# Edge counts by matmul: residue words, two banks per ScalarE move, halved sorts and row sums by additions

## What was changed

In the lists: the 16 places of a batch are packed into four words, each of which gives its four places as its remainders by 16, 17, 19 and 21; the two counts of cleared banks share a fifth word, and a line's seven counts for ScalarE share four words. In the tally: TensorE's sequencer loads five words per batch and takes a remainder per matmul; ScalarE moves and clears two neighbouring banks at a time (seven moves per line, one of them of a single unit); each move's part of the line is stored by its own transfer, seven per line; the row sums are kept per move and added once at the end by VectorE. In the sort: the last two strides of each column sort, and all strides across, run half by half of the columns, and the transposes follow the halves. In `stage_mean_in`: the strided reduction becomes seven additions of whole blocks.

```diff
+MODULI = (16, 17, 19, 21)
+PERIOD = 16 * 17 * 19 * 21
+UNIT_OF = [PERIOD // m * pow(PERIOD // m, -1, m) for m in MODULI]
+PACK = 1 << 10
...
+                def last_within():
+
+                    for q in range(2):
+                        exchange(*apart_half(key[:, 1, :], q, 2), *apart_half(key[:, 0, :], q, 2))
+                        exchange(*apart_half(key[:, 0, :], q, 1), *apart_half(key[:, 1, :], q, 1))
+                        dve.sem_inc(lanes_sorted, 1)
...
-                    if m == 1:
-                        dve.sem_inc(across_sorted, 2)
-                    for i in range(1, m):
-                        d = 1 << (m - 1 - i)
-                        was, now = turned[:, (i - 1) % 2, :], turned[:, i % 2, :]
-                        if i < m - 1:
-                            exchange(*apart(now, d), *apart(was, d))
-                        else:
-                            for q in range(2):
-                                exchange(*apart_half(now, q, d), *apart_half(was, q, d))
-                                dve.sem_inc(across_sorted, 1)
+                        cols = slice(q * COLS // 2, (q + 1) * COLS // 2)
+                        for i in range(1, m):
+                            d = 1 << (m - 1 - i)
+                            exchange(*apart(turned[:, i % 2, cols], d), *apart(turned[:, (i - 1) % 2, cols], d))
+                        dve.sem_inc(across_sorted, 1)
                     for q in range(2):
                         dve.wait_ge(side_ready, 4 * (m - 1) + q + 3)
-                        old, new = half(pB[:, :], q), half(key[:, 0, :], q)
-                        exchange(new[:, 0, :], new[:, 1, :], old[:, 0, :], side[:, q, :])
+                        new = half(key[:, 0, :], q)
+                        exchange(new[:, 0, :], new[:, 1, :], pB[:, q * COLS // 2:q * COLS // 2 + COLS // 4], side[:, q, :])
                     at = 0
                     s = COLS // 4
-                    while s > 1:
+                    while s > 2:
                         exchange(*apart(key[:, 1 - at, :], s), *apart(key[:, at, :], s))
                         at = 1 - at
                         s //= 2
-                    assert at == 1
-                    for cols in (slice(0, COLS // 2), slice(COLS // 2, COLS)):
-                        exchange(*apart(key[:, 0, cols], 1), *apart(key[:, 1, cols], 1))
-                        dve.sem_inc(lanes_sorted, 1)
+                    assert at == 0
+                    last_within()
...
-                        for b in range(q * BLKS // 2, (q + 1) * BLKS // 2):
-                            last = nc.tensor.transpose(pT[:, b * P:(b + 1) * P], key[:, 0, b * P:(b + 1) * P], k.ident[:, :])
+                        for b in mine(q):
+                            last = nc.tensor.transpose(at(pT, b), key[:, 0, b * P:(b + 1) * P], k.ident[:, :])
                         last.then_inc(across_in, 1)
                     for q in range(2):
                         pe.wait_ge(across_sorted, 2 * (m - 1) + q + 1)
-                        for b in (b for b in range(BLKS) if b // (BLKS // 4) % 2 == q):
-                            last = nc.tensor.transpose(pB[:, b * P:(b + 1) * P], turned[:, (m - 1) % 2, b * P:(b + 1) * P],
-                                                       k.ident[:, :])
+                        for b in mine(q):
+                            last = nc.tensor.transpose(at(pB, b), at(turned[:, (m - 1) % 2, :], b), k.ident[:, :])
...
-                    now = brow[:, 0:BATCHES * BATCH].rearrange("p (n s) -> p n s", s=BATCH)
-                    ts(k.slots[:, :, 0:BATCH], now, 15, 8, ALU.bitwise_and, ALU.logical_shift_left)
-                    pair = k.slots[:, :, BATCH:BATCH + 2]
-                    step(ts(pair, now.rearrange("p n (h s) -> p n h s", h=2)[:, :, :, 0], 1, None,
-                            ALU.logical_shift_right))
-                    step(ts(pair, pair, float(AHEAD + 1), None, ALU.add))
+                    rows = brow[:, 0:BATCHES * BATCH]
+                    step(ts(place[:, :], rows, 15, None, ALU.bitwise_and))
+                    each = place[:, :].rearrange("p (n j) -> p n j", j=4)
+                    step(ts(whole[:, :], each[:, :, 0], float(UNIT_OF[0]), None, ALU.mult))
+                    for j in range(1, 4):
+                        step(stt(whole[:, :], each[:, :, j], float(UNIT_OF[j]), whole[:, :], ALU.mult, ALU.add))
+                    step(nc.vector.tensor_copy(k.slots[:, :, 0:4], whole[:, :].rearrange("p (n j) -> p n j", j=4)))
+                    firsts = rows.rearrange("p (n h s) -> p n h s", h=2, s=BATCH // 2)[:, :, :, 0]
+                    step(ts(pair[:, :, :], firsts, 1, None, ALU.logical_shift_right))
+                    step(stt(pair[:, :, 0], pair[:, :, 1], float(PACK), pair[:, :, 0], ALU.mult, ALU.add))
+                    step(ts(k.slots[:, :, 4], pair[:, :, 0], float((AHEAD + 1) * (PACK + 1)), None, ALU.add))
...
+                    by_line = erow[:, :].rearrange("p (b u) -> p b u", u=UNITS)
+                    step(ts(both[:, 0::2, 0:6], by_line[:, 0::2, 1:12:2], 2, None, ALU.logical_shift_right))
+                    step(ts(both[:, 0::2, 6:7], by_line[:, 0::2, 12:13], 2, None, ALU.logical_shift_right))
+                    step(ts(both[:, 1::2, 0:7], by_line[:, 1::2, 0:13:2], 2, None, ALU.logical_shift_right))
+                    step(nc.vector.tensor_copy(both[:, :, 7:8], both[:, :, 6:7]))
+                    step(stt(k.ends[:, :, :], both[:, :, 1::2], float(PACK), both[:, :, 0::2], ALU.mult, ALU.add))
...
+        EVEN = [(u, 2) for u in range(0, UNITS - 1, 2)] + [(UNITS - 1, 1)]
+        ODD = [(0, 1)] + [(u, 2) for u in range(1, UNITS, 2)]
...
-                    sp.wait_ge(taken, UNITS * i + UNITS)
-                    sp.dma_start(by_block[:, i, :, :], line[:, par, 0:NSLAB, :]).then_inc(line_out[par], 16)
+                    for j, (unit, n) in enumerate(ODD if par else EVEN):
+                        tiles = slice(2 * unit, min(2 * (unit + n), NSLAB))
+                        sp.wait_ge(taken, MOVES * i + j + 1)
+                        sp.dma_start(by_block[:, i, tiles, :], line[:, par, tiles, :]).then_inc(line_out[par], 16)
...
-                dve.wait_ge(summed, NB)
+                dve.wait_ge(taken, MOVES * NB)
+                step(nc.vector.tensor_reduce(k.deg[:, 0, :], parts[:, :, :], axis=AX.X, op=ALU.add))
...
-                    _, until = load(k.ends[0:1, i, 0:UNITS], engines=[act.engine], min_val=1, max_val=BATCHES * BATCH)
+                    _, ends = load(k.ends[0:1, i, :], engines=[act.engine], min_val=0, max_val=PACK * PACK - 1,
+                                   skip_runtime_bounds_check_because="two counts of ten bits")
                     if not isinstance(i, int) or i >= 2:
-                        act.wait_ge(line_out[par], 16 * t)
-                    for u in range(UNITS):
-                        n = 2 if u < UNITS - 1 else 1
-                        act.wait_ge(stepped, until[u])
-                        nc.scalar.activation(line[:, par, 2 * u:2 * u + n, :].rearrange("p a n -> p (a n)"),
-                                             acc[:, (first + u) % 8, 0:n * SW], ACT.Relu,
-                                             accum_out=parts[:, par, u:u + 1]).then_inc(taken, 1)
-                        act.wait_ge(taken, UNITS * i + u + 1)
-                        nc.scalar.copy(acc[:, (first + u) % 8, 0:n * SW], nought[:, 0:n * SW]).then_inc(cleared, 1)
-                    act.wait_ge(taken, UNITS * i + UNITS)
-                    nc.scalar.activation(junk[:, par, :], parts[:, par, :], ACT.Relu,
-                                         accum_out=k.deg[:, 0, bass.ds(i, 1)]).then_inc(summed, 1)
+                        act.wait_ge(line_out[par], 16 * MOVES * t)
+                    for j, (unit, n) in enumerate(ODD if par else EVEN):
+                        act.wait_ge(stepped, ((ends[j // 2] >> 10) if j % 2 else ends[j // 2]) & (PACK - 1))
+                        tiles = slice(2 * unit, min(2 * (unit + n), NSLAB))
+                        at = (first + unit) % 8 * 2 * SW
+                        bank = flat[:, at:at + (tiles.stop - tiles.start) * SW]
+                        nc.scalar.activation(line[:, par, tiles, :].rearrange("p a n -> p (a n)"), bank, ACT.Relu,
+                                             accum_out=parts[:, bass.ds(i, 1), j]).then_inc(taken, 1)
+                        act.wait_ge(taken, MOVES * i + j + 1)
+                        nc.scalar.copy(bank, nought[:, 0:(tiles.stop - tiles.start) * SW]).then_inc(cleared, n)
...
-                    _, slot = load(k.slots[0:1, n, 0:BATCH], engines=[pe.engine],
-                                   min_val=0, max_val=15 * SW, skip_runtime_bounds_check_because="masked to four bits")
-                    _, free = load(k.slots[0:1, n, BATCH:BATCH + 2], engines=[pe.engine], min_val=AHEAD + 1,
-                                   max_val=PAIRS + 8)
```

(86 more changed lines are left out.)

## What the kernel has to compute

```python
# first graph layer
h = node_embed @ W.T + b
deg = segment_sum(ones, src) + 1.0
m = h * deg[:, None] ** -0.5
agg = segment_sum(m[dst], src) + m            # C @ m + m
out = agg * deg[:, None] ** -0.5
# second graph layer, used twice
s = segment_sum(x[src], dst)                  # C.T @ x
agg1 = s / maximum(segment_sum(ones, dst), 1.0)[:, None]
```

## The kernel as it stood

| | |
|---|---|
| median of 3 runs | 5129.22 us |
| the profiled execution's own time / its span | 5131.4 us / 5129.9 us |
| sort stage, start to the last exchange | about 0 to 560 us, VectorE busy 438.13 us |
| short stage of lists | about 560 to 641 us |
| tally stage, first to last matmul | 641.1 to 1727.3 us, 178 batches, 49 lines |
| 128x512 fp32 ScalarE move, of 256 columns, row-sum read, zero copy of 512 | 591, 377, 193, 589 ns |
| VectorE compares of a batch, 128x2048 and 128x4096 | 1225, 2285 ns |
| VectorE fp32 minimum of two tiles, 128x1024 and 128x512 | 1250, 693 ns |
| VectorE idle in the sort, before first exchanges across and back | 10.9 and 12.9 us |
| PE clock granted in the tally | 0.65 |

### One profiled run, no edit

How to read it: one execution, slowest core, us unless ns; L and a number is a source line. 1 busy time by engine, 2 the same in 40 slices (tenths; PEclk the granted TensorE clock), 3 DMA queues, 4 the chain that set the end, 5 groups by cost and what they waited for, 6 DMA issues and landing times. The chain is left out here.

```text
span 5129.9 us, 59244 instructions
## 1 busy us (share of the span) xinstructions
PE 3731.9 (73%) x18234; PEld 2759.6 (54%) x18238; DVE 2667.9 (52%) x3013; ACT 1480.8 (29%) x3539; POOL 537.9 (10%) x540
## 2 busy tenths in 40 slices
PE   5811255554555499999798889999879999719992
PEld 3511133333333266666565647777638888618882
DVE  6798655555555443434386549999930111214342
ACT  3200167676677522222132220000020000104342
POOL 2200200000000000000021130000020000141214
PEclk9955666666666699999898899999989999659996
DMA  2000054444444477777600246666557778331214
GB/s 65 1 0 0 20 193 151 137 148 154 153 146 141 159 240 225 239 226 238 188 1 0 80 165 263 263 251 269 221 178 304 311 310 317 141 107 66 91 50 158
DMA packets 446912, 817.07 MB, mean 159 GB/s; under 512 B 12809, under 2 KB 415203, under 8 KB 432704
## 3 DMA queue, kind: packets, MB, share of 16 engines
q1 hardware_dynamic: 426784, 754.35, 41.7%
q0 software_dynamic: 20000, 61.23, 3.3%
HBM read 585.81 MB, written 229.72 MB: 159 GB/s over the span
## 5 line engine op out<-in xcount | busy, mean ns | idle before, releaser
L757 PE MATMUL acc<-wide,hot 128*128 128x256 bf16 x2848 | 561.3, 377 | 535.8 <-ACT acc L733 263.8
L757 PEld LDWEIGHTS acc<-wide,hot 128*128 128x128 bf16 x2848 | 364.6, 128 | 732.2 <-issue 610.4
L973 PE MATMUL cS<-m_parts,turned 128*128 128x512 f32 x2401 | 708.6, 417 | 0.7
L1724 PE MATMUL f1A<-u_parts,f_piece 128*128 128x512 f32 x2401 | 582.5, 406 | 21.8 <-DMA f_piece<-counts 21.8
L1650 DVE TENSOR_REDUCE f_seen<-f_piece 128x256 f32<-128x6400 f32 (+1 forms) x50 | 563.0, 11261 | 44.7 <-PE f1D L1743 34.0
L1724 PE MATMUL f2A<-u_parts,f_piece 128*128 128x512 f32 x2401 | 549.9, 392 | 23.1 <-DMA f_piece<-counts 23.1
L1724 PEld LDWEIGHTS f1A<-u_parts,f_piece 128*128 128x128 f32 x2401 | 471.8, 197 | 123.8 <-DMA f_piece<-counts 23.1
L1724 PEld LDWEIGHTS f2A<-u_parts,f_piece 128*128 128x128 f32 x2401 | 453.8, 189 | 119.6 <-DMA f_piece<-counts 25.2
L701 DVE TENSOR_TENSOR hot<-ramp,twice 128x2048 bf16<-128x2048 bf16 x178 | 218.1, 1225 | 481.7 <-PE acc L757 471.9
L729 ACT ACTIVATE line<-acc 128x512 f32<-128x512 f32 (+1 forms) x637 | 366.3, 575 | 300.9 <-PE acc L757 172.2
L973 PEld LDWEIGHTS cS<-m_parts,turned 128*128 128x128 f32 x2401 | 409.4, 190 | 56.1 <-DVE turned L913 4.3
(11 more groups left out here) (347 smaller groups left out, 4365.8 us busy)
## 6 DMA issues: line engine op xcount, KB each, us to landing
f_piece<-counts SPq DMA_DIRECT2D x50, 3200.0 KB, 10.5
counts<-line SPq DMA_DIRECT2D x49, 3200.0 KB, 10.9
rows<-counts SPq DMA_DIRECT2D x49, 3200.0 KB, 12.4
f_piece<-counts SPq DMA_DIRECT2D x50, 3072.0 KB, 10.3
h_raw<-in_L_ffn_w SPq DMA_DIRECT2D x16, 1024.0 KB, 7.4
rest<-p_res POOLq DMA_DIRECT2D x14, 896.0 KB, 4.8
f_old<-rest SPq DMA_DIRECT2D x48, 256.0 KB, 10.5
inbox<-blank SPq DMA_DIRECT2D x8, 1024.0 KB, 13.4
```

Of the source, the lines that this page charges most:

```text
L757: last = nc.tensor.matmul(flat[:, bass.ds(slot[s], SW)], hot[:, par, s, :], wide[:, par, s, :], start=False, stop=False, skip_group_check= ...
L973: last = nc.tensor.matmul(pS[par][:, :, :].rearrange("p a d -> p (a d)"), tile[:, n, :], m_parts[:, b, :, :].rearrange("p a d -> p (a d)") ...
L1724: last = nc.tensor.matmul(pA[par][j][:, :, :].rearrange("p a d -> p (a d)"), tile[:, b - lo_b, j * P:(j + 1) * P], u_parts[:, b, :, :].rea ...
```

## On the chip

New time over old: 0.9525, so faster.

The kernel takes 4885.98 us in the median (4885.19 to 4886.7), against 5129.54 us before: a ratio of 0.9525, 95% interval 0.9508 to 0.9541, or 244 us less. The spans of the two profiled executions differ by 246.2 us (5129.9 and 4883.7).

| stretch | before, us | after, us | difference |
|---|---|---|---|
| start to the first tally matmul (sort, lists) | 641.1 | 636.1 | -5.0 |
| tally, first to last matmul | 1086.2 | 949.0 | -137.2 |
| last tally matmul to the first sum of the next stage | 49.4 | 39.3 | -10.1 |
| first mean stage's matmuls | 655.5 | 574.6 | -80.9 |
| from there to the second mean stage's first matmul | 145.5 | 138.2 | -7.3 |

What follows compares the result with a forecast made beforehand. It took ScalarE and TensorE to pace the tally, with VectorE's 605.80 us busy as floor. 5129 - 205 (tally) - 75 (first mean stage) - 8 (sort) gave about 4841 us; predicted 4845 us, range 4750 to 4970.

Steps and rivals of the forecast that it cites:

- The tally's 205 us: Tally, 1087 us long: expected at about 880 us, 205 less, with ScalarE and TensorE sharing the pace.
- the moves: Tally, ScalarE: a pair of banks costs about 2.1 us instead of 2.48; six pairs save 2.3 us per line.
- ScalarE's words: Tally, ScalarE's sequencer before each line: loading four words for thirteen saves perhaps 2.5 us per line.
- The sum: Tally, ScalarE: dropping the sum of row sums saves 0.4 us per line.
- TensorE's batch of 4.2 us: Tally, TensorE: five words for eighteen but sixteen remainders; batch about 4.2 us instead of 5.05, 750 us in all.
- some 130 us of waits: Tally: TensorE and ScalarE still wait for each other, more with coarser moves; about 880 us against 750 of batches.
- The remainders: Tally, rival: they cost TensorE's sequencer more than the loads; 8 us per batch, kernel about 5383 us; slower 0.08.
- Seven stores move the same bytes and stay hidden: Tally: storing each line in seven transfers moves the same bytes and stays hidden; no time given.
- The first mean stage: Its matmuls, 655.5 us: additions of about 7.8 us a half replace 11.26, TensorE takes over; about 580 us, 75 less.
- Sort and lists: Sort halves hide perhaps 15 us of waits, cost 7 in smaller operations: 8 less; longer list work hides behind gather.

## Review

### Why the prediction was right, and where its terms were not

The time, forecast at 4845 us within 4750 to 4970, came out at 4886. The main cause is the tally stage, where TensorE adds edge counts into PSUM's banks and ScalarE moves them out line by line: 137 us of the 246, and there the time that two sequencers spend on register words. From each batch's last matmul to the next one's first, TensorE lost 580 us before and 376 after, of which register loads are 300. The second cause is the first mean stage, 81 us, where additions replaced a strided reduction. Steps of one or two edits lead from the tally of before to that of after: 1086.2 us; with TensorE's residue words and the seven stores but ScalarE's line as it was, 1002.7; with ScalarE's counts packed and unchecked and the sums moved to the end, 903.1; with two banks per move, 949.0. So the steps are -83.5, -99.6 and +45.9 us. They depend on their order: in the finished kernel, eighteen words put back for TensorE alone cost 72 us, and one store per line cost 75. They also move the granted clock: it is 0.62, 0.69 and 0.66 in the last three tallies, and by the matmuls' busy time (622, 598 and 606 us) some 23 us of the middle step and 7 of the last can be the clock's, an estimate.

**The tally's 205 us were 137: the moves had the wrong sign.** The forecast counted 2.3 us a line, 113 us in all, for two banks per move. ScalarE's instructions did get that cheap (1.02 us for 1024 columns, as extrapolated; 98 us less busy), but one-bank moves put back alone made the kernel faster, 4842.7 us, with a tally 46 us shorter. A cheaper ScalarE bought nothing: with the pair it waited for TensorE 260 us instead of 95, and TensorE for it 154 instead of 136. That a pair can start only when both its banks are full, and gives both back only at its end, fits these waits; it was not tested apart from the width. Some 18 of the 46 us lie elsewhere: with one-bank moves TensorE's register loads were 20 us shorter in sum, for a reason that stays open.

**ScalarE's words: right, for another reason.** Thirteen words against a few were put at 2.5 us a line, as loads. With thirteen words and the per-line sum put back beside one-bank moves, the gap before a line was 4.79 us against 1.86, and the tally 99.6 us longer. The load itself hardly changed (medians 1.285 and 1.174 us); by the sequencer's records the bounds checks of the thirteen words took 2.91 us. The sum, counted at 0.4 us, ran beside the load and cost nothing.

**TensorE's batch of 4.2 us was mis-sized.** The forecast took 4.2 us without waits (750 us over 178 batches) and some 130 us of waits. Measured, a batch took 5.3 us with waits (949.0 us over 178), and 4.5 or more without the 154 us that TensorE waited for clears: so the batches were forecast at least 45 us too short, the waits at most 24. What was missing is the price of a short load. A load of five words took 0.59 us for every fourth record and 1.23 for the others, and 1.35 or 2.14 beside the packets of the stores. Spacing the records by eight words instead of five took 101 us off the tally, to a kernel of 4787.3 us, some 23 of them perhaps by the clock; leaving the stores out took 92 us off. The remainders, feared as the way to a slower kernel, cost 46 ns each on the sequencer (83 against 37): with the granted clock near 1.0 (2.4 GHz) sixteen matmuls went from 2.07 us to twice 1.48, with it near 0.5 (1.2 GHz) they stayed at 3.4 to 3.6. They also took an overlap away: before, the next batch's load began 0.87 us ahead of a batch's last matmul (median of the starts), with remainders 0.05 us behind it, and with the eighteen words put back 0.82 us ahead again.

**"Seven stores move the same bytes and stay hidden" was wrong, both ways.** Against one store per line the seven gain: one store put back makes the tally 75 us longer, of which 63 are longer register loads, because beside a burst of 3.2 MB three register loads of four take 4.23 us, and it shows the last store again at the stage's end, 9 us of the 10 gained there. But they are not hidden either: without any store the tally was 92 us shorter.

**The first mean stage: right.** Forecast 75 us less, measured 80.9; the strided reduction put back gave 655.6 us, as before. The additions took 7.3 us a half (forecast 7.8), and TensorE's matmuls then run for 574.6 us against 558.0 in the second mean stage, which has no sums. Another 7.3 us came off the stretch behind it, and went back (145.8 us) with the reduction.

**Sort and lists: 8 us forecast, 5.0 measured**, not tested apart.

The total came closer than the tally's term, which missed by 68 us: the forecast had nothing for the 10 us at the tally's end, the 7 behind the mean stage and the 6 elsewhere, and the mean stage gave 6 more than forecast. That is luck, not the mechanism.

### What to carry to other kernels

When engines hand buffers around in small pieces, read the sequencers' own rows: a load of a few words, a bounds check per word or the place where a record begins can outweigh the engine's work. Before widening an instruction to save its fixed cost, see whether its engine still paces the stage; if others wait less for it than it waits for them, the coarser handshake can cost more than it saves. And a store that hides behind compute may still slow the loads of registers: spread it over the stage.

### What the runs showed of the hardware

Register loads from SBUF by TensorE's sequencer, medians in us, from the trace's records; "packets" are loads with a mean of one or more DMA packets in flight while they ran:

| load | quiet | packets, seven stores a line | packets, one store a line |
|---|---|---|---|
| 16 words | 1.11 | 1.49 | 3.57 |
| 5 words, five apart, every fourth | 0.59 | 1.35 | 1.81 |
| 5 words, five apart, the others | 1.23 | 2.14 | 4.23 |
| 5 words, eight apart | 0.58 | 1.24 | not run |

The Trainium skill, page "Runtime: NRT & Kernel Launch", section "Instruction fetch mechanics", puts a register load from HBM at about 200 ns per register. No run here loads from HBM; from SBUF sixteen words took 1.11 us in quiet, 69 ns each, and 3.57 us beside a store. Why a record's place matters was not measured, only that it does: the fast ones begin a multiple of 16 bytes behind the table's start (every fourth of 20 bytes, each of 32), which no further spacing tested. Checked words cost ScalarE's sequencer 2.91 us for thirteen, 0.22 us each, more than loading them (1.29 us for all).
